# Moving loads, lookups and one second layer between the chunks of a two-layer CIN recommender kernel

## The chip, the cores and the metric

One NeuronCore of a Trainium2 chip runs the whole kernel. Its engines work side by side and meet at semaphores: TensorE (PE in the profile) multiplies, VectorE (DVE) and ScalarE (ACT) do elementwise work, GpSimd (POOL) issues the gathers from the embedding tables, SyncE (SP) issues nearly all other DMAs. The metric is the device time in microseconds of one execution, as the median of several runs.

## What is computed

For 1024 samples, 39 ids each pick a row of 16 numbers from 39 tables (1,000 to 125,000 rows). On the resulting `x0[b, 39, 16]` two CIN layers work, and their sums go with 16 dense features through a small MLP:

```python
e = stack([tbl_f[ids[:, f]] for f in range(39)])         # [B, 39, 16]
x = e
for W in (W0, W1):                                       # W0 [128, 39*39], W1 [128, 128*39]
    inter = (x[:, :, None, :] * e[:, None, :, :]).reshape(B, last * 39, 16)
    x = einsum('bid,hi->bhd', inter, W)
    outs.append(x.sum(axis=-1))                          # [B, 128] each
h = concatenate(outs + [dense_ctx], axis=-1)             # [B, 272]
h = relu(h @ W_top1 + b1); h = relu(h @ W_top2 + b2)     # 512, then 256 wide
y = h @ W_top3
```

The first layer needs every product of two fields. The second is only wanted summed over the 16 positions, so the kernel forms, for each sample, the inner products of `x1` with the fields (a "gram" of 128 x 40) and multiplies those with W1.

## The kernel before

**Chunks and tiles.** 32 chunks of 32 samples each; four chunks are a tile of 128 samples. The constant `CHUNKS` is 4, `ALL` is 32. In chunk number `c`, `k, s = divmod(c, CHUNKS)`.

**What one chunk does.**
- GpSimd gathers table rows into `emb` (L395), 4 fields of 32 samples in one gather, so ten gathers for 39 fields. `emb` has eight buffers (`EMB_SLOTS`); for chunk `c` it waits until chunk `c - 8` has been stored (L391).
- SP stores `emb` to a scratch in DRAM (`store`, L306), waits until it has landed, and loads it back in the layouts that the products need: six "front" loads (`load`, L318), four "back" loads and four "turned" ones (`load_rest`, L322). `items` has four slots.
- VectorE multiplies (`multiply(c, 0)` needs the front loads, `multiply(c, 1)` and `(c, 2)` the back loads), transposes a small tile (`turn`) and spreads it (`diagonal`).
- TensorE sums the products with W0 in six groups of eight matmuls (`sum_pairs`, L720; group 1 waits for `multiply(c, 1)`, group 3 for `multiply(c, 2)`), adds the squares (L728) and, a chunk later, forms the gram (`gram_chunk`, L741). ScalarE copies x1 (`copy_x1`, L441) and the gram (`copy_gram`, L451) out of PSUM. TensorE's first group of chunk `c` waits for `copy_x1(c - 1)`.

**What one tile adds.** In the tile's following chunks TensorE runs the second layer (78 matmuls, L756; in the chunk with `s == 1`, between its groups 3 and 4), then `mlp1` (`s == 2`), `mlp2` and `mlp3` (`s == 3`). Between them ScalarE copies `z2`, VectorE adds the dense part (`add_hid1`, L620) and ScalarE applies the relus.

**Lookups.** In chunks 1 to 16 some of the 16 smallest tables are not gathered: TensorE multiplies a one-hot matrix, which VectorE builds by comparing the ids with row numbers (`one_hots`, L604), with the table in SBUF (`small_group`, L706). Four chunks (one "span") are looked up together, in groups of four fields: `LOOKED_UP` says how many fields for each span. VectorE sums the parts of a group (`sum_group`, L612), ScalarE stores the span's result to the scratch (`store_small`, L428), and the front loads of the span's chunks wait for that. With 16 fields looked up a chunk needs six gathers, with 8 fields eight. The groups of the first span run ahead of chunk 0; `AMID` says in which chunk the later ones run, `STORED_IN` in which chunk's pass ScalarE stores a span. The ids come to all partitions by a transfer of their own (`load_ids`).

**What sets the order.** It is written out by hand, each engine's program being one loop over the chunks, with waits where a semaphore is needed. An engine does its instructions in that order, so a wait holds all that is behind it. On SP's queue before the change, chunk `c` of 1 to 23 is: front loads of `c`, store of `c + 1` (which waits for that chunk's gathers), back and turned loads of `c`, then at some chunks ids, a piece of W1 (`load_w1`, eight pieces, four of them at the start) or the MLP's weights.

The functions that the change touches:

## Time and profile before

| what | before |
|---|---|
| median of 3 runs | 406.54 us (404.94 to 407.21) |
| the profiled execution's own time | 408.21 us |
| its span, first to last instruction | 406.4 us |
| TensorE busy | 371.8 us, 91% |
| GpSimd busy | 273.1 us, 67% |
| VectorE busy | 219.0 us, 54% |
| ScalarE busy | 91.1 us, 22% |
| mean granted TensorE clock | 0.979 |

Times in the rows are microseconds from the start of the span. The span is one execution and not one of the three runs; a time that is read from its rows is compared with 406.4. In a timeline a row is a run of like instructions: start, length, engine, line and operation, output and inputs with shapes, count, and in brackets how long the engine stood idle before it and what ended that. "SPq" and "ACTq" are the issues of DMAs on those engines' queues: the length is that of the issue, not of the transfer. A granted clock of 1.00 is 2.4 GHz, 0.50 is 1.2 GHz. GpSimd shows as busy for 0.94 us of each gather and idle for 0.3 us of issue, so seven tenths is a GpSimd that never rests.

### The profile page before, as it was taken

Reading aid. Unit: us, or ns where it says so; the run is one execution under the profiler, and the core shown is the slowest. Engines: PE = TensorE matmul, PEld = TensorE weight load, DVE = VectorE, ACT = ScalarE, POOL = GpSimd, SP = SyncE. Lnnn points to the kernel's source line nnn. Section 1 sums busy time; section 2 is a strip of 40 time slices with the busy share of each in tenths; the row PEclk is TensorE's granted clock in tenths of the full one; section 3 lists DMA queues with packets and bytes.
Section 4 is the critical chain, followed back from the end, with each engine's and each line's share of the span. In section 5 each row is a group of like instructions: output and inputs, shape, how many; then the busy total and the mean of one; then the engine's idle time right before and its main releaser. Section 6 shows DMA issues by size and latency. Waiting matters only on the chain.

```text
span 406.4 us, 10323 instructions
## 1 busy us (share of the span) xinstructions
PE 371.8 (91%) x4272; PEld 353.7 (87%) x4272; DVE 219.0 (54%) x408; ACT 91.1 (22%) x224; POOL 273.1 (67%) x270
## 2 busy tenths in 40 slices
PE   1658598699989999899999999999999999999987
PEld 1438598599989999899999999999999999999886
DVE  2974695687494955754555546553655163355000
ACT  6150021120222201321232214220422042103302
POOL 5777777777777877777777777777777777700000
PEclk9999699979999999999999999999999999999989
DMA  7876888785647672376776755645463455442000
GB/s 221 234 138 124 200 212 147 182 222 127 154 100 177 147 161 41 78 158 160 160 157 154 151 135 128 136 96 114 125 135 76 81 123 126 99 95 82 0 2 0
DMA packets 104221, 52.42 MB, mean 129 GB/s; under 512 B 73712, under 2 KB 86512, under 8 KB 104144
## 3 DMA queue, kind: packets, MB, share of 16 engines
q1 hardware_dynamic: 87916, 48.60, 48.4%
q0 software_dynamic: 8448, 2.18, 6.6%
q10 hardware_dynamic: 7812, 1.00, 1.7%
q8 instruction: 33, 0.54, 0.6%
q14 instruction: 12, 0.10, 0.1%
HBM read 47.78 MB, written 3.95 MB: 127 GB/s over the span
## 4 chain that ended last, share of the span: by engine, by line
PE 78%; POOL 11%; issue 4%; DMA 3%; DVE 2%; SPq 1%; ACT 0%; DVEq 0%
PE x_ps L720 39%; PE misc_ps L756 18%; POOL emb L395 11%; PE gram_ps L741 8%; PE x_ps L728 4%; PE misc_ps L772 3%; PE hot_bank L706 2%; DMA emb<-table_dram,rows_sb 2%; PE misc_ps L765 2%; PE misc_ps L764 2%; DVE pairs L557 1%; DMA items<-scratch 1%; PE misc_ps L779 1%; DVE hot L604 1%; PE gram_ps L802 1%
## 5 line engine op out<-in xcount | busy, mean ns | idle before, releaser
L395 POOL DMA_INDIRECT emb<-table_dram,rows_sb x264 | 271.9, 1030 | 80.4 <-issue 79.2
L720 PE MATMUL x_ps<-w,pairs 127*128 127x128 f32 x1536 | 195.6, 284 | 14.5 <-DVE pairs L557 14.5
L557 DVE TENSOR_TENSOR pairs<-items 127x512 f32<-127x512 f32 x224 | 140.9, 682 | 119.1 <-PE x_ps L728 68.2
L720 PEld LDWEIGHTS x_ps<-w,pairs 127*128 127x128 f32 x1536 | 183.9, 198 | 18.1 <-DVE pairs L557 12.5
L756 PE MATMUL misc_ps<-gram,w_sb 128*128 128x128 f32 x624 | 72.6, 279 | 1.1 <-DVE gram L627 1.1
L756 PEld LDWEIGHTS misc_ps<-gram,w_sb 128*128 128x128 f32 x624 | 71.9, 195 | 1.2 <-issue 1.2
L451 ACT COPY gram<-gram_ps 128x320 f32<-128x320 f32 x126 | 45.7, 456 | 40.2 <-PE misc_ps L765 23.8
L441 ACT COPY x_sb<-x_ps 128x512 f32<-128x512 f32 x32 | 18.7, 585 | 144.1 <-PE x_ps L728 136.5
L604 DVE TENSOR_TENSOR hot<-ids_f,row_numbers 125x1280 bf16<-125x1280 f16 (+1 forms) x56 | 38.9, 756 | 1.3 <-DMA row_numbers<-numbers_dram 1.3
L741 PE MATMUL gram_ps<-spread_e,x_sb 32*128 32x80 f32 x1024 | 36.3, 278 | 0.7 <-ACT x_sb L441 0.7
L741 PEld LDWEIGHTS gram_ps<-spread_e,x_sb 32*128 32x128 f32 x1024 | 31.5, 186 | 4.6 <-ACT x_sb L441 0.9
L706 PEld LDWEIGHTS hot_bank<-small_parts,hot 125*128 125x128 bf16 x432 | 14.5, 101 | 11.5 <-issue 8.3
L706 PE MATMUL hot_bank<-small_parts,hot 125*128 125x48 bf16 x432 | 16.3, 190 | 8.1 <-DVE hot L604 7.9
L728 PE MATMUL x_ps<-ws,pairs 64*128 64x128 f32 (+1 forms) x256 | 22.9, 297 | 0.0
L456 ACT COPY z_sb<-misc_ps 128x128 f32<-128x128 f32 x8 | 2.1, 266 | 90.4 <-PE misc_ps L756 90.4
L728 PEld LDWEIGHTS x_ps<-ws,pairs 64*128 64x128 f32 (+1 forms) x256 | 16.8, 186 | 4.0 <-issue 0.2
L575 DVE TENSOR_TENSOR spread_e<-turned,consts_sb 128x256 f32<-128x256 f32 x64 | 18.2, 324 | 0.0
L612 DVE TENSOR_REDUCE small_emb<-hot_bank 128x64 f32<-128x192 f32 x12 | 4.2, 353 | 20.2 <-PE hot_bank L706 20.2
L567 DVE STREAM_TRANSPOSE turned<-turn_in 128x256 f32<-128x256 f32 x32 | 14.0, 437 | 1.0 <-DMA turn_in<-scratch 0.9
L772 PE MATMUL misc_ps<-hid,wt_sb 128*128 128x128 f32 x112 | 13.7, 275 | 0.0
L772 PEld LDWEIGHTS misc_ps<-hid,wt_sb 128*128 128x128 f32 x112 | 13.1, 192 | 0.0
L765 PE MATMUL misc_ps<-z_sb,wt_sb 128*128 128x128 f32 x56 | 10.8, 275 | 0.0
(41 smaller groups left out, 104.2 us busy)
## 6 DMA issues: line engine op xcount, KB each, us to landing
items<-scratch SPq DMA_DIRECT2D x158, 144.0 KB
items<-scratch SPq DMA_DIRECT2D x125, 72.0 KB
emb<-table_dram,rows_sb POOLq DMA_INDIRECT x264, 6.8
turn_in<-scratch SPq DMA_DIRECT2D x128, 32.0 KB
w_sb<-w_dram SPq DMA_DIRECT2D x7, 320.0 KB
scratch<-emb SPq DMA_DIRECT2D x32, 40.0 KB
scratch<-emb SPq DMA_DIRECT2D x15, 80.0 KB
ids_f<-ids_scratch SPq DMA_DIRECT2D x2, 512.0 KB, 4.3
```

What stands on the lines that cost most here:

```text
L395: pool.indirect_dma_start(out=emb[:, e, g, :], out_offset=None, in_=table, in_offset=bass.IndirectOffsetOnAxis(ap=rows_sb[:, c, g:g + 1], ...
L441: nc.scalar.copy(x1_sb[:, c % 2].rearrange("p (u q) i -> p u (q i)", u=2), x1_ps[:].rearrange("p (u n) -> p u n", u=2)[:, :, 0:2 * H]).the ...
L451: nc.scalar.copy(dst[:, :, r], gram_ps[r][:, 0:gram_cols].rearrange("p (q j b) -> p q j b", j=J, b=SB)).then_inc(done, 1)
L557: last = nc.vector.tensor_tensor(by_block(pairs[0:QUADS, buf, at + x, :]), by_strip(items[0:QUADS, slot, FACTOR[n], :]), by_strip(items[0: ...
L604: nc.vector.tensor_tensor(hot[0:SP, at % HOTS, 0:depth[f], :], ids_f16[0:SP, id_slot(n), x:x + 1, :].to_broadcast([SP, depth[f], P]), row_ ...
L706: mm = nc.tensor.matmul(hot_ps(n)[:, at:at + PARTS * WIDTH], hot[0:SP, (n * GROUP + x) % HOTS, m, :], small_parts[0:SP, first_slot[f] + m, ...
L720: mm = nc.tensor.matmul(x1_block(q), pairs[0:QUADS, c % 2, 1 + g, q * P:(q + 1) * P], w0[0:QUADS, g, :], start=(g == 0 and q % 2 == 0), st ...
L728: mm = nc.tensor.matmul(x1_block(q), pairs[rows, c % 2, 0, q * P:(q + 1) * P], ws[rows, :], start=False, stop=(c + 1 < ALL), skip_group_ch ...
L741: mm = nc.tensor.matmul(gram_ps[r][:, q * J * SB:(q + 1) * J * SB], x1_sb[rows, c % 2, q, :], spread_e[rows, c % SPREADS, q].rearrange("p ...
L756: mm = nc.tensor.matmul(misc_ps[:, 0:P], w1_sb[:, n, :], gram[:, j, :], start=(n == 0), stop=(n == FIELDS - 1))
L765: mm = nc.tensor.matmul(at, wt1_sb[:, 1, m * P:(m + 1) * P], z2_sb[:], start=False, stop=True)
L772: mm = nc.tensor.matmul(misc_ps[:, m * P:(m + 1) * P], wt2_sb[:, n, m * P:(m + 1) * P], hid1[:, n, :], start=(n == 0), stop=(n == M1 - 1))
```

## The change

- SP: in chunks 1 to 4 the store of the next chunk goes behind the back loads (chunks 1 to 3) or behind the back and turned loads (chunk 4); from chunk 5 on it stays between front and back loads. `load_rest` is split into `load_back` and `load_turned`.
- W1: no piece is loaded at the start; three pieces go behind chunk 0's loads, one each behind chunks 1 to 3, two behind chunk 4. The second span's ids are loaded behind chunk 0's loads instead of behind chunk 1's store.
- Row numbers: instead of a 576 KB transfer, 18 more columns of `consts` and one VectorE copy with a broadcast.
- Lookups: sixteen fields for chunks 5 to 8 and eight for chunks 9 to 12 (before: eight and sixteen). The second span's four groups run in chunks 0 to 3 and are stored in ScalarE's pass of chunk 4; one group runs in chunk 5 instead of two, none in chunk 4.
- TensorE: the first tile's second layer runs behind chunk 4's products instead of inside chunk 5; for that, the gram of chunk 3 is formed in the middle of chunk 4, and ScalarE copies it there.
- VectorE: `sum_group` and `add_hid1` move between `turn` and the third products.

```diff
-LOOKED_UP = (SMALL, SMALL // 2, SMALL, SMALL)
+LOOKED_UP = (SMALL, SMALL, SMALL // 2, SMALL)
...
-AMID = {1: (4,), 2: (5,), 4: (6,), 5: (7, 8), 6: (9,), 8: (10,), 9: (11, 12), 10: (13,)}
-STORED_IN = {3: 1, 7: 2, 11: 3}
+EARLY = CHUNKS
+AMID = {0: (4,), 1: (5,), 2: (6,), 3: (7,), 5: (8,), 6: (9,), 8: (10,), 9: (11, 12), 10: (13,)}
+LOOKED_UP_AT = ((2, 4), (4,))
+STORED_IN = {4: 1, 7: 2, 11: 3}
...
 STORES_AHEAD = range(1, 24)
+STORED_AFTER = {1: 2, 2: 2, 3: 2, 4: 3}
...
-W1_AFTER = range(1, 5)
+W1_AFTER = {0: range(0, 3), 1: range(3, 4), 2: range(4, 5), 3: range(5, 6), 4: range(6, 8)}
...
@@ SP @@
-                if n == 1:
-                    sp.dma_start(row_numbers[:].rearrange("p m b -> p (m b)"), numbers).then_inc(row_numbers_loaded, 16)
...
-            for n in range(W1_PIECES // 2):
-                load_w1(n)
             for c in range(ALL):
                 if c <= STORES_AHEAD.start or c > STORES_AHEAD.stop:
                     store(c)
-                if c == 1:
+                load(c)
+                stored_after = STORED_AFTER.get(c, 1) if c in STORES_AHEAD else 0
+                if stored_after == 1:
+                    store(c + 1)
+                load_back(c)
+                if stored_after == 2:
+                    store(c + 1)
+                load_turned(sp, c)
+                if c == 0:
                     sp.wait_ge(ids_stored, 16)
                     load_ids(1)
-                load(c)
-                if c in STORES_AHEAD:
+                if stored_after == 3:
                     store(c + 1)
-                load_rest(c)
                 if c in LOAD_IDS:
                     load_ids(LOAD_IDS[c])
-                if c in W1_AFTER:
-                    load_w1(W1_PIECES // 2 + c - W1_AFTER.start)
+                for n in W1_AFTER.get(c, ()):
+                    load_w1(n)
...
@@ ScalarE @@
-                if c >= 2:
+                if c >= 2 and c != EARLY + 1:
                     for r in range(BANKS):
                         copy_gram(c - 2, r)
-                if c + 1 == ALL:
+                if c in (EARLY, ALL - 1):
                     for r in range(BANKS):
                         copy_gram(c - 1, r)
...
@@ VectorE @@
             dve.wait_ge(consts_loaded, 16)
+            nc.vector.tensor_copy(row_numbers[:], consts_sb[:, C_NUMBERS:C_ALL, None].to_broadcast([P, C_ALL - C_NUMBERS, P])
+                                  ).then_inc(row_numbers_ready, 1)
...
-                    for n in range(3):
-                        multiply(c + 1, n)
-                        if n == 0 and amid:
-                            sum_group(amid[0])
-                        if n == 1:
-                            turn(c + 1)
+                    multiply(c + 1, 0)
+                    multiply(c + 1, 1)
+                    turn(c + 1)
+                    if CHUNKS <= c < ALL - 2 and c % CHUNKS == 2:
+                        if c // CHUNKS == 1:
+                            dve.wait_ge(dense_copied, 2 * M1)
+                        add_hid1(c // CHUNKS - 1)
+                    if amid:
+                        sum_group(amid[0])
+                    multiply(c + 1, 2)
                     diagonal(c + 1)
                     for n in amid[1:]:
                         one_hots(n)
                         sum_group(n)
-                if CHUNKS <= c < ALL - 2 and c % CHUNKS == 2:
-                    if c // CHUNKS == 1:
-                        dve.wait_ge(dense_copied, 2 * M1)
-                    add_hid1(c // CHUNKS - 1)
...
@@ TensorE @@
                     sum_pairs(c, g)
-                    if g in (2, 4) and g // 2 <= len(AMID.get(c, ())):
-                        small_group(AMID[c][g // 2 - 1])
-                    if k >= 1 and s == 1 and g == 3:
-                        if k == 1:
-                            pe.wait_ge(w1_loaded, 16 * W1_PIECES)
+                    if c == EARLY and g == 3:
+                        gram_chunk(c - 1)
+                    if g in LOOKED_UP_AT[c == 0][0:len(AMID.get(c, ()))]:
+                        small_group(AMID[c][LOOKED_UP_AT[c == 0].index(g)])
+                    if k >= 2 and s == 1 and g == 3:
                         second_layer(k - 1)
...
-                if 1 <= c < ALL - 1:
+                if c == EARLY:
+                    pe.wait_ge(w1_loaded, 16 * W1_PIECES)
+                    second_layer(0)
+                elif 1 <= c < ALL - 1:
                     gram_chunk(c - 1)
```

## Rows read from the trace of the kernel before

**Rows 1.** The page's slices: busy tenths in 40 slices of 10.2 us.
```profile
PE   1658598699989999899999999999999999999987
...
POOL 5777777777777877777777777777777777700000
```

**Rows 2.** The page's chain that ended last: share of the span by line.
```profile
PE x_ps L720 39%; PE misc_ps L756 18%; POOL emb L395 11%; PE gram_ps L741 8%; PE x_ps L728 4%; PE misc_ps L772 3%; PE hot_bank L706 2%; DMA emb<-table_dram,rows_sb 2%; PE misc_ps L765 2%; PE misc_ps L764 2%; DVE pairs L557 1%; DMA items<-scratch 1%; PE misc_ps L779 1%; DVE hot L604 1%; PE gram_ps L802 1%
```

**Rows 3.** Timeline of TensorE, chunks 4 to 7: start, us, operation, idle before.
```profile
79.14 0.41 PE L706 MATMUL hot_bank<-small_parts,hot 125*128 125x48 bf16 x10 [1.42 <-DVE hot L604]
...
81.70 5.46 PE L720 MATMUL x_ps<-w,pairs 127*128 127x128 f32 x24
...
118.50 1.13 PE L720 MATMUL x_ps<-w,pairs 127*128 127x128 f32 x8 [1.67 <-DVE pairs L557]
```

**Rows 4.** Timeline of TensorE, second layers, chunk 29 and after.
```profile
311.76 8.87 PE L756 MATMUL misc_ps<-gram,w_sb 128*128 128x128 f32 x78
...
349.87 3.84 PE L720 MATMUL x_ps<-w,pairs 127*128 127x128 f32 x32
353.54 8.87 PE L756 MATMUL misc_ps<-gram,w_sb 128*128 128x128 f32 x78
...
374.89 1.16 PE L720 MATMUL x_ps<-w,pairs 127*128 127x128 f32 x8
...
387.56 10.50 PE L756 MATMUL misc_ps<-gram,w_sb 128*128 128x128 f32 x78 [1.09 <-DVE gram L627]
```

**Rows 5.** Windows of 2 us: busy by engine, granted clock, DMA share, GB/s.
```profile
82.00:84.00 2.00, 2.00 (x11) 2.00 (x11) 1.26 (x3) 0.00 (x0) 1.60 (x2) 0.50 0.46 97
388.00:390.00 2.00, 2.00 (x11) 2.00 (x11) 0.00 (x0) 0.00 (x0) 0.00 (x0) 0.50 0.04 8
```

**Rows 6.** The page's groups: busy us, mean ns, idle before, releaser.
```profile
L395 POOL DMA_INDIRECT emb<-table_dram,rows_sb x264 | 271.9, 1030 | 80.4 <-issue 79.2
```

**Rows 7.** Waits of GpSimd: us in total, times, longest us.
```profile
POOL emb L395 <- DMA scratch<-emb: 0.9, 3, 0.3
```

**Rows 8.** Timeline of GpSimd: gather 33, last gathers of chunks 29 to 31.
```profile
48.42 1.50 POOL L395 DMA_INDIRECT emb<-table_dram,rows_sb  x1 [0.31 <-issue]
...
329.62 0.94 POOL L395 DMA_INDIRECT emb<-table_dram,rows_sb  x1 [0.31 <-issue]
...
342.72 0.94 POOL L395 DMA_INDIRECT emb<-table_dram,rows_sb  x1 [0.30 <-issue]
...
355.62 0.94 POOL L395 DMA_INDIRECT emb<-table_dram,rows_sb  x1 [0.30 <-issue]
```

**Rows 9.** Timeline of SP's queue: issues for chunk 4 and chunk 29.
```profile
60.75 2.79 SPq L279 DMA_DIRECT2D items<-scratch  x6
67.61 1.51 SPq L303 DMA_DIRECT2D scratch<-emb  x2
...
334.99 1.04 SPq L303 DMA_DIRECT2D scratch<-emb  x2
338.27 4.33 SPq L279 DMA_DIRECT2D items<-scratch  x10
```

**Rows 10.** Timeline of VectorE: products of chunk 29, first products of chunk 30.
```profile
344.23 1.29 DVE L557 TENSOR_TENSOR pairs<-items 127x512 f32<-127x512 f32 x2 [5.92 <-DMA items<-scratch]
...
348.26 1.85 DVE L557 TENSOR_TENSOR pairs<-items 127x512 f32<-127x512 f32 x3
...
356.03 1.29 DVE L557 TENSOR_TENSOR pairs<-items 127x512 f32<-127x512 f32 x2 [5.45 <-DMA items<-scratch]
```

**Rows 11.** Timeline of ScalarE before the stall at 118.50.
```profile
117.25 0.63 ACT L462 ACTIVATE hid<-hid_sum 128x512 f32<-128x512 f32 x1 [5.94 <-DVE hid_sum L620]
```

**Rows 12.** Timeline of VectorE: first work, a lookup, w0's addition.
```profile
6.69 0.83 DVE L589 TENSOR_TENSOR gram<-gram,small_parts 125x640 f32<-125x640 f32 x1 [6.69 <-ACT small_parts L421]
...
10.63 3.03 DVE L604 TENSOR_TENSOR hot<-ids_f,row_numbers 125x1280 bf16<-125x1280 f16 x4 [1.33 <-DMA row_numbers<-numbers_dram]
...
27.68 0.95 DVE L648 TENSOR_TENSOR w<-w,pairs 128x768 f32<-128x768 f32 x1
```

More of the change, by code:

```diff
@@ L126, with build @@
 C_EYE = C_MASK + SB
-C_ALL = C_EYE + SMALL
-def build(nc, ids, ids_small, first_rows, table, small, depth, consts, numbers, w0a, w0b, w0_squares, w1, dense, wt1, wtd, wtd_strips, b1, wt2, b2, wt3, out):
+C_NUMBERS = C_EYE + SMALL
+C_ALL = C_NUMBERS + sum(DEPTHS)
+def build(nc, ids, ids_small, first_rows, table, small, depth, consts, w0a, w0b, w0_squares, w1, dense, wt1, wtd, wtd_strips, b1, wt2, b2, wt3, out):
     first_slot = [sum(depth[0:f]) for f in range(SMALL + 1)]
@@ L219, in build @@
         ids_copied = sem("ids_copied")
-        row_numbers_loaded = sem("row_numbers_loaded")
+        row_numbers_ready = sem("row_numbers_ready")
         small_loaded = [sem(f"small_loaded{n}") for n in range(EARLY_GROUPS)]
@@ L320, in load, with load_back @@
                 load_parts(sp, c, FRONT[0:SHARED] if c == 0 else FRONT, front_loaded)
-            def load_rest(c):
+            def load_back(c):
                 load_parts(sp, c, BACK[0:1] if c == 0 else BACK, back_loaded)
-                load_turned(sp, c)
             def load_ids(h):
@@ L487, in _ @@
             act.wait_ge(consts_loaded, 16)
-            nc.scalar.copy(eye_f16[:], consts_sb[0:SMALL, C_EYE:C_ALL]).then_inc(ids_small_ready, 1)
+            nc.scalar.copy(eye_f16[:], consts_sb[0:SMALL, C_EYE:C_NUMBERS]).then_inc(ids_small_ready, 1)
             act.wait_ge(ids_small_loaded, 16)
@@ L598, in one_hots @@
                 if n == 0:
-                    dve.wait_ge(row_numbers_loaded, 16)
+                    dve.wait_ge(row_numbers_ready, 1)
                 for x in range(GROUP):
@@ L867, in constants @@
         c[p, C_MASK + p % ROWS // WIDTH] = 1
-    c[0:SMALL, C_EYE:C_ALL] = np.eye(SMALL)
-    return c
-def row_numbers():
-    import numpy as np
-    numbers = np.concatenate([np.arange(SP * d).reshape(SP, d) for d in DEPTHS], axis=1)
-    r = np.zeros((P, sum(DEPTHS), P), np.float16)
-    r[0:SP] = numbers[:, :, None]
-    return r.reshape(P, sum(DEPTHS) * P)
+    c[0:SMALL, C_EYE:C_NUMBERS] = np.eye(SMALL)
+    c[0:SP, C_NUMBERS:C_ALL] = np.concatenate([np.arange(SP * d).reshape(SP, d) for d in DEPTHS], axis=1)
+    return c
 def pair_fields():
@@ L950 @@
         "consts": constants(),
-        "numbers": row_numbers(),
         "w0a": w0a,
@@ L971 @@
     build(nc, *[aps[n] for n in ("ids", "ids_small", "first_rows", "table", "small")], depth,
-          *[aps[n] for n in ("consts", "numbers", "w0a", "w0b", "w0_squares", "w1", "dense",
+          *[aps[n] for n in ("consts", "w0a", "w0b", "w0_squares", "w1", "dense",
                                  "wt1", "wtd", "wtd_strips", "b1", "wt2", "b2", "wt3")], out)
```

## The prediction

> **What bounds the kernel now.** I read the page's slices first: TensorE is busy in nine tenths or more of nearly every slice from about 85 us on, so what it does not use lies before that; GpSimd stands at seven tenths right up to 356 us [rows 1]. The chain of waits says the same by line: 11% of the span is the gathers on GpSimd (L395), which in its list all lie before 62 us, the rest nearly all TensorE's products [rows 2]. So there are two regimes in order, and TensorE's timeline shows the seam [rows 3]: chunk 4's lookup still waits 1.42 us, and the 24 products behind it, at 81.70, take 5.46 us where 32 undisturbed ones take 3.84 [rows 4]; the granted clock from 82 to 84 us is 0.50, the 1.2 GHz level [rows 5]. After that one stall stands out, 1.67 us at 118.50, and it returns once, a tile later.
>
> The view that decides is the third, the gathers. GpSimd waits for nothing but its own issue (79.2 of 80.4 us idle, 0.3 us a gather) and 0.9 us in all for stores [rows 6, 7]. It is a chain of 264 gathers whose last begins at 355.62, whatever the other engines do [rows 8]. Chunks 17 to 31 need ten each: from the last of chunk 29 (329.62) to the last of chunk 31 (355.62) 26.0 us, 13 a chunk. TensorE needs a tile of four chunks between two second layers, 311.76 to 353.54, 10.4 a chunk [rows 4]. So TensorE closes in on the gathers as the end nears. How near is it already? For chunk 29 SP stores at 334.99, when the rows have landed, and issues the first loads at 338.27 [rows 9]. VectorE's first step for it starts at 344.23, after 5.92 us of waiting for the load, and its third ends at 348.26 + 1.85 = 350.11 [rows 10]. TensorE's first four groups there run from 349.87 to the second layer at 353.54, some 0.92 us each [rows 4]; the fourth needs VectorE's third step and begins near 352.6. The slack is 352.6 − 350.1 = 2.5 us. For chunk 31: from the last gather's start to VectorE's first step it took 14.6 us for chunk 29 and 13.3 for chunk 30 (342.72 to 356.03), so its first group could start at 355.62 + 14 + 1.3 = 370.9 against 374.89: 4 us of slack.
>
> **The change part by part.** *Stores behind the second loads.* In chunk 4 SP issues the first loads at 60.75, stands before store(5) until 67.61 and issues the second loads only behind its 1.51 us, at 69.2 [rows 9]. Behind the first loads' 2.79 us they can go at 63.6, 5.6 us sooner, and VectorE's second step and TensorE's second group with them. In chunks 1 to 3 two stores (some 1 us) change places with four loads (1.7 us). What is queued behind comes later by at most that: the stores, which GpSimd does not feel since its buffers are eight chunks deep, and the four turned loads, which are small and wanted after the second products.
>
> *First second layer in front of chunk 5.* 78 products, 8.87 us by the row [rows 4], leave chunk 5 and stand behind chunk 4; chunk 3's product with x1 moves one place up with its four ScalarE copies. Chunk 4's last 24 products ended at 87.2. With the second loads 5.6 us sooner, its lookup gone to chunk 3 (about 1 us) and no half-clock stretch (2.5 us; these overlap in part), it ends near 80, and the layer near 89, about where chunk 5 began, with the layer done: 9 us of lead. What stands against it: chunk 5's rows now need the eighth lookup group, which VectorE sums behind chunk 4's turn, and ScalarE's four stores after that; I put the first loads 3 us later than before. The second layer covers that; without this cover those 3 us show. It also needs all of W1, whose last two pieces SP now issues behind chunk 4.
>
> *W1 and row numbers.* Four pieces of W1 (1.28 MB) and the row_numbers transfer (0.58 MB) leave the first 20 us, where chunk 0 gains 1 to 2 us. Three pieces and the doubled id transfer, 1.5 MB, go behind chunk 0's loads and ahead of chunk 1's store. SP is free there while it waits for gathers; the transfers cost chunk 1 between nothing and, at the 240 GB/s of the best slices, 6 us; I take 2, about what chunk 0 gains.
>
> *add_hid1 and the lookup's sum.* The stall at 118.50 has its cause on ScalarE: the relu waits 5.94 us for VectorE's addition, which comes after all of chunk 7's products, and copy_x1, which TensorE needs, stands behind the relu [rows 11]. The addition now goes ahead of the lookup's sum and the third products: both stalls go, 3.3 us more of lead. Queued behind its wait are those third products, which TensorE wants three groups later.
>
> Lead before the end: about 12 us. **What takes it back.** The number of gathers does not change: two fewer in each of chunks 5 to 8, two more in each of 9 to 12, 264 again. The last one stays where it is, so all lead above 2.5 us turns into TensorE waiting at chunks 28 and 29. Idleness has a price: behind the waits before 81.70, 24 products lost 2.5 us; the last second layer, behind short waits, takes 10.50 us where one takes 8.87, 1.6 lost, with the clock at 0.50 from 388 to 390 [rows 3 to 5]; the lone 1.67 us at 118.50 cost nothing. Bounds 0 and 2.5; I take 1.6, as the work behind chunk 29's wait is such a second layer.
>
> *The new copy.* The row numbers become one VectorE copy of 2304 elements a partition, behind consts. The trace has no such copy: at the lookups' rate (4 of 1280 in 3.03 us) it is 1.4 us, at that of w0's addition (768 in 0.95 us) 2.9 us [rows 12]. VectorE's first work starts at 6.69 [rows 12], so for VectorE it is hidden. But it runs from about 3.5 us, beside the first gathers, and a gather beside VectorE's work is longer: 1.50 us at 48.42 where the plain one is 0.94 [rows 8]. What is lost at the head of this chain comes back at its end. Bounds 0 and 2.9; I take 0.5, that row's surcharge.
>
> The Trainium skill, "SBUF — State Buffer", section "SBUF: two separate sides", states that while VectorE runs a two-port operation, such as an fp32 copy within SBUF, GpSimd cannot write its descriptors at all. No row here shows such a copy; by that rule the chain would lose the copy's whole length, which is rival (c).
>
> **Sum**, against the profiled execution's span of 406.4: −2.5 (the slack there is) + 1.6 (clock) + 0.5 (copy) = −0.4. That execution's own time was 408.21, 1.8 above its span; the median of the runs, 406.54, lies 1.7 below that. Applied to the median: 406.1 us. About 0.5%, 2 us, is what a measurement here can tell from no change.
>
> **Rivals.** (a) The tail gives its slack whole: the wait at chunk 29 leaves the clock at 2.4 GHz, or its loads come as fast as chunk 30's (1.3 us sooner). Then −2.5 to −4, where chunk 31's slack is next: 402.5 to 404. For it: 118.50. Against: chunks 28 and 29 would hold several waits in a row. 20%. (b) The gathers speed up and do not bind. They lose 271.9 − 264 × 0.94 = 24 us to surcharges [rows 6, 8]; should the moved lookups give half of it back, the 12 us of lead stand: 394.5. Against: VectorE's work only moves. 7%. (c) Slower: the copy holds GpSimd's first gather for its full length. Place: 3.5 us, in front of gather 1; price up to 2.9, so −2.5 + 1.6 + 2.9 = +2.0, and +2.9 with the dearer clock loss: 408.5 to 409.4. It decides from 0.9 us on, where the sum turns positive. For it: the chain of gathers has no gap to absorb it. Against: the one surcharge row I have is 0.56. 17% for +2 and more; the Trainium skill's rule above speaks for this one. (d) The change does not give its lead, since the 1.5 MB ahead of chunk 1 or the late eighth lookup group eats it. As long as 2.5 of the 12 us are left the end is the same, so it lies within the forecast.
>
> **How the numbers follow.** Forecast, within 2 us of before (404.5 to 408.6): 56%. Faster 27%, (a) and (b); slower 17%, (c). The range leaves out (b) and the outer ends of (a) and (c): 403 to 409.
>
> **What would show it.** Right: the second layer between chunks 4 and 5, no TensorE wait from there to chunk 27, none at chunks 7 and 11; the last gather at 355.6 to 357; TensorE waiting for VectorE, and VectorE for loads, at chunks 28 and 29; a granted clock of 0.50 near 350. Wrong: a last gather before 354 or after 358, or no idle TensorE between 325 and 355.

## The result, and the profile after

The changed kernel took 404.07 us (median of 20 runs, 400.64 to 408.11) against 406.92 us for the kernel before (20 runs, 404.94 to 409.70) on the same chip, 2.85 us or 0.7% less. The ratio is 0.9908 with a 95% interval of 0.9887 to 0.9929: faster by 0.7 to 1.1%. The ratios here and below leave out the runs that are over 1.5% above the fastest of their kernel, while the medians are over all runs; left out are five of these twenty, five of twelve with W1 at the start, three and two of twelve with the early layer and with both layers moved on the kernel before, and one of twelve with the old order. The profiled execution took 407.21 us (span 405.4, mean granted clock 0.975) and is among the longest of the twenty, so it shows an end that is worse than most. Its span is only 1.0 us below the 406.4 of before.

The page first. The rows are the busy tenths of TensorE and GpSimd in 40 slices, then the chain that ended last by line, then the gathers' group (busy, mean ns, idle before).

```profile
PE   1749599999999999999999999999999998899987
POOL 5777777777777777777777777777777777710000
...
POOL 62%; issue 19%; PE 13%; DMA 3%; SPq 1%; DVE 0%; ACT 0%; DVEq 0%
...
L403 POOL DMA_INDIRECT emb<-table_dram,rows_sb x264 | 272.6, 1032 | 80.3 <-issue 80.0
```

In the kernel before, the chain was TensorE's and the gathers held 11% of it, all early [rows 2]. Now GpSimd holds 62% and its issues most of another 19%: the chain runs on GpSimd up to chunk 29 and only then crosses to TensorE. The gathers themselves are the same: 272.6 us busy against 271.9 [rows 6]. The two weak slices of TensorE at the right of its row (88) are where it waits for them.

TensorE's timeline: the first second layer, the start of chunk 5, chunk 7, the second layer of tile 5, chunk 29 and the last layer (start, us, operation, idle before).

```profile
83.98 8.97 PE L766 MATMUL misc_ps<-gram,w_sb 128*128 128x128 f32 x78
92.80 2.84 PE L730 MATMUL x_ps<-w,pairs 127*128 127x128 f32 x24
...
112.63 1.13 PE L730 MATMUL x_ps<-w,pairs 127*128 127x128 f32 x8 [0.74 <-ACT x_sb L449]
...
304.61 8.87 PE L766 MATMUL misc_ps<-gram,w_sb 128*128 128x128 f32 x78
...
344.40 1.16 PE L730 MATMUL x_ps<-w,pairs 127*128 127x128 f32 x8 [1.61 <-DVE pairs L565]
346.76 5.49 PE L730 MATMUL x_ps<-w,pairs 127*128 127x128 f32 x24 [1.20 <-DVE pairs L565]
352.04 9.30 PE L766 MATMUL misc_ps<-gram,w_sb 128*128 128x128 f32 x78
...
386.48 10.57 PE L766 MATMUL misc_ps<-gram,w_sb 128*128 128x128 f32 x78 [1.10 <-DVE gram L635]
```

The second layer of tile 5 stands at 304.61 where it stood at 311.76 [rows 4]. This start is the best single ruler in these traces: from there the undisturbed way to the end is always the same. I call 311.76 minus this start the *lead*: 7.15 us here. Of it, almost all is gone 47 us later: the next second layer starts at 352.04 against 353.54, a lead of 1.5. Before, the two starts are 41.78 us apart, here 47.43; the difference of 5.65 is nearly all in the waits of 1.61 and 1.20 and the 24 products that take 5.49 instead of 2.9 us.

The reason for the 5.49 is in the windows (busy by engine, then granted clock, DMA share, GB/s).

```profile
346.00:348.00 2.00, 1.24 (x6) 1.24 (x7) 2.00 (x5) 0.00 (x0) 1.70 (x2) 0.52 0.25 22
348.00:350.00 2.00, 2.00 (x11) 2.00 (x11) 1.35 (x4) 0.00 (x0) 1.40 (x2) 0.50 0.50 49
352.00:354.00 2.00, 2.00 (x16) 2.00 (x15) 0.00 (x0) 0.00 (x0) 1.39 (x3) 0.77 0.30 81
```

Behind the two waits the granted clock stands at 1.2 GHz, the level of [rows 5], until after 352 us.

What TensorE waits for there is a chain GpSimd, SP, VectorE. Timelines of GpSimd (last gather of chunk 29, last of all), SP (store and first loads of chunk 29) and VectorE (its first products).

```profile
329.79 0.95 POOL L403 DMA_INDIRECT emb<-table_dram,rows_sb  x1 [0.30 <-issue]
356.25 0.95 POOL L403 DMA_INDIRECT emb<-table_dram,rows_sb  x1 [0.30 <-issue]
```

```profile
332.80 1.05 SPq L310 DMA_DIRECT2D scratch<-emb  x2
337.23 4.33 SPq L286 DMA_DIRECT2D items<-scratch  x10
```

```profile
343.05 1.29 DVE L565 TENSOR_TENSOR pairs<-items 127x512 f32<-127x512 f32 x2 [7.75 <-DMA items<-scratch]
```

The gathers stand where they stood: 329.79 against 329.62, the last at 356.25 against 355.62 [rows 8]. But SP could store chunk 29 at 332.80, 3.01 us behind the start of its last gather; in the kernel before it was 5.37 us (329.62 to 334.99) [rows 8, 9]. VectorE waits 7.75 us for the loads against 5.92 [rows 10].

At the head, GpSimd's first two gathers and VectorE's new copy:

```profile
3.75 1.65 POOL L403 DMA_INDIRECT emb<-table_dram,rows_sb  x1 [0.28 <-POOL rows_sb L390]
6.38 0.96 POOL L403 DMA_INDIRECT emb<-table_dram,rows_sb  x1 [0.16 <-issue]
```

```profile
3.91 1.36 DVE L639 CAST row_numbers<-consts_sb 128x2304 f16<-128x2304 f32 x1 [3.91 <-DMA consts_sb<-consts_dram]
```

The copy takes 1.36 us, and the gather beside it 1.65 us instead of 1.09; it ends 0.13 us after the copy.

### The profile page after: what moved, and what is told of

It reads as the page before. It is cut to its first block, busy times and chain, and to the rows that moved or that the text cites. A ratio compares the mean times of both kernels' runs of the same rounds, so it can differ in the third digit from the quotient of the medians.

```text
span 405.4 us, 10323 instructions
## 1 busy us (share of the span) xinstructions
PE 374.1 (92%) x4272; PEld 355.9 (88%) x4272; DVE 221.2 (55%) x409; ACT 90.4 (22%) x224; POOL 273.8 (68%) x270
## 4 chain that ended last, share of the span: by engine, by line
POOL 62%; issue 19%; PE 13%; DMA 3%; SPq 1%; DVE 0%; ACT 0%; DVEq 0%
POOL emb L403 62%; PE misc_ps L766 5%; PE x_ps L730 5%; PE gram_ps L751 1%; DMA items<-scratch 1%; DMA scratch<-emb 1%; SPq L286 1%; DMA emb<-table_dram,rows_sb 1%; PE gram_ps L812 1%; DMA first_sb<-first_rows_dram 0%; PE x_ps L738 0%; PE misc_ps L782 0%; PE x_ps L800 0%; PE x_ps L797 0%; POOL rows_sb L390 0%
## 5 line engine op out<-in xcount | busy, mean ns | idle before, releaser
L403 POOL DMA_INDIRECT emb<-table_dram,rows_sb x264 | 272.6, 1032 | 80.3 <-issue 80.0
L730 PE MATMUL x_ps<-w,pairs 127*128 127x128 f32 x1536 | 196.8, 286 | 11.9 <-DVE pairs L565 11.2
L464 ACT COPY z_sb<-misc_ps 128x128 f32<-128x128 f32 x8 | 2.1, 266 | 93.1 <-PE misc_ps L766 93.1
L782 PE MATMUL misc_ps<-hid,wt_sb 128*128 128x128 f32 x112 | 13.7, 275 | 0.0
L774 PE MATMUL misc_ps<-gram,wt_sb 128*128 128x128 f32 x56 | 10.8, 275 | 0.0
```

The costliest lines, as they stand in the source:

```text
L403: pool.indirect_dma_start(out=emb[:, e, g, :], out_offset=None, in_=table, in_offset=bass.IndirectOffsetOnAxis(ap=rows_sb[:, c, g:g + 1], ...
L730: mm = nc.tensor.matmul(x1_block(q), pairs[0:QUADS, c % 2, 1 + g, q * P:(q + 1) * P], w0[0:QUADS, g, :], start=(g == 0 and q % 2 == 0), st ...
L782: mm = nc.tensor.matmul(misc_ps[:, m * P:(m + 1) * P], wt2_sb[:, n, m * P:(m + 1) * P], hid1[:, n, :], start=(n == 0), stop=(n == M1 - 1))
```

## The experiments

Each is the kernel before or the kernel after with one edit. Ratios are to the kernel before on the same chip. "Lead" is taken as above, from one profiled execution each.

**Do the gathers bind?** Two runs leave out one gather in each of chunks 17 to 24, so the chain ends some 10 us sooner; the edit is the same in both kernels.

```diff
+FEWER = range(17, 25)
...
                 for g in range(gathers[c]):
+                    if g == 5 and c in FEWER:
+                        continue
```

In the kernel before:

> The kernel before, which leaves out one gather (the sixth) in each of chunks 17 to 24, eight in all, so that GpSimd's chain ends some 10 us sooner; those rows stay what an earlier chunk left. Theory 1: the kernel before does not wait for its gathers, so nothing changes: ratio 0.998 to 1.002. Rival (the gathers already cost the kernel before something): 2 us or more less, ratio under 0.995.

Measured: 406.58 us, ratio 0.9984 (0.996 to 1.0008), with the last gather at 345.91: nothing changes, as theory 1 had it.

In the kernel after:

> The changed kernel with the same eight gathers left out. Theory 1: the lead of TensorE, 7.2 us at chunk 28 by the trace, now reaches the end: about 7 us less than before, ratio 0.981 to 0.984, with no TensorE wait at chunks 28 and 29 and no fall of the clock there. Theory 2 (TensorE sets the end): the same as the changed kernel, ratio 0.990 to 0.993.

Measured: 401.02 us, ratio 0.9855 (0.9825 to 0.9885), below the interval of the change itself. TensorE's timeline of this run, second layers of tiles 5 to 7:

```profile
307.00 8.87 PE L769 MATMUL misc_ps<-gram,w_sb 128*128 128x128 f32 x78
348.78 8.87 PE L769 MATMUL misc_ps<-gram,w_sb 128*128 128x128 f32 x78
...
382.79 8.95 PE L769 MATMUL misc_ps<-gram,w_sb 128*128 128x128 f32 x78 [1.09 <-DVE gram L638]
```

The first two are 41.78 us apart, as before the change; there is no wait at chunks 28 and 29 and no half clock. So the chain of gathers costs the kernel before at most 0.4% and the changed kernel some 0.5% (0.9908 to 0.9855). The spread says the same: the six runs lie between 400.25 and 403.09 us, while eleven of the changed kernel's twenty lie above 403.09; in the kernel before, the spread stays (404.72 to 408.21 with fewer gathers). So, as far as six runs show, the gathers account for most of the changed kernel's long executions. The gain is a little less than expected; the lead in this profile was 4.8 us, not the 7.15 on which the expectation rested.

**Which part gives the lead?** First VectorE's order alone, in the kernel before (add_hid1 and the lookup's sum ahead of the third products):

```diff
-                    for n in range(3):
-                        multiply(c + 1, n)
...
+                    multiply(c + 1, 0)
+                    multiply(c + 1, 1)
+                    turn(c + 1)
...
+                        add_hid1(c // CHUNKS - 1)
+                    if amid:
+                        sum_group(amid[0])
+                    multiply(c + 1, 2)
```

> The kernel before with one part of the change alone: VectorE's order (add_hid1 and the sum of a lookup between turn and the third products). Theory 1 (the gathers set the end from chunk 28 on, and the kernel before had 2.5 to 4 us of slack against them): the two stalls at chunks 7 and 11, 3.3 us, go, a lead of about 3 us is all that the tail can use, so this part alone brings about as much as the whole change, 2.5 to 3.5 us less than before, ratio 0.991 to 0.994. Theory 2 (TensorE sets the end throughout, each part of the change brings its own share, and the second layer's place is the larger one): clearly less than the whole change, 1 to 2 us, ratio 0.995 to 0.998.

Measured: 403.02 us, ratio 0.989 (0.9858 to 0.9922): as fast as the whole change. Lead 6.0 us (tile 5's layer at 305.77), no wait at chunk 29, 0.20 us at chunk 31. No TensorE stall is left at chunks 7 and 11, and ScalarE's relu at chunk 7, which waited 5.94 us [rows 11], finds the sum ready:

```profile
108.57 0.66 ACT L462 ACTIVATE hid<-hid_sum 128x512 f32<-128x512 f32 x1
```

The run moves the addition and the lookup's sum together; they were not tried singly.

Then the changed kernel with VectorE's old order:

> The changed kernel with VectorE's order of before (add_hid1 behind the whole of the next chunk's products, a lookup's sum behind the first). Theory 1: the stalls of 1.7 us at chunks 7 and 11 come back, the lead of some 7 us falls to 3.7, still about what the tail can use: ratio 0.990 to 0.995. Theory 3 (VectorE's order alone is what brings the gain, the other parts bring nothing of their own): ratio 0.997 to 1.001.

Measured: 406.41 us, ratio 1.0001 (0.9963 to 1.0039), lead 0.2 us. Theory 1, by which a gain was to be left, missed; the ratio is the one of theory 3, that the order alone brings the gain. TensorE's timeline shows what the old order does here:

```profile
72.67 0.36 PE L716 MATMUL hot_bank<-small_parts,hot 125*128 125x48 bf16 x8 [1.81 <-DVE hot L612]
...
116.68 1.89 PE L730 MATMUL x_ps<-w,pairs 127*128 127x128 f32 x8 [3.12 <-ACT x_sb L449]
```

The stall at chunk 7 is not the 1.67 us of before but 3.12: TensorE arrives earlier and waits longer for the same late addition. What the layer in front of chunk 5 gave is paid back there and, by 1.81 us, at chunk 3's lookup.

And the changed kernel with the first second layer back in chunk 5, all else changed:

```diff
-                if c == EARLY:
-                    pe.wait_ge(w1_loaded, 16 * W1_PIECES)
-                    second_layer(0)
-                elif 1 <= c < ALL - 1:
+                if 1 <= c < ALL - 1:
```

> The changed kernel with the first second layer back inside chunk 5 and chunk 3's gram back behind chunk 4. Theory 1: TensorE's lead shrinks to some 3 us, which is about what the tail can use, so the time stays that of the changed kernel: ratio 0.989 to 0.994. Theory 2 (the second layer's place is what brings the gain): most of the gain is gone, ratio 0.996 or more.

Measured: 406.1 us, ratio 1.0006 (0.9978 to 1.0034), lead -0.65 us: theory 1 missed, and theory 2, that the layer's place is what brings the gain, has the ratio. TensorE's timeline and SP's, chunk 5:

```profile
88.82 1.66 PE L730 MATMUL x_ps<-w,pairs 127*128 127x128 f32 x8 [3.04 <-DVE pairs L565]
92.11 3.78 PE L730 MATMUL x_ps<-w,pairs 127*128 127x128 f32 x16 [1.62 <-DVE pairs L565]
```

```profile
81.77 2.81 SPq L286 DMA_DIRECT2D items<-scratch  x6
```

Chunk 5's first loads go out at 81.77 us, where they went at 73.30 before: they need the lookups' result in the scratch, and SP waits for that. Without the layer in front, TensorE waits for them, 4.7 us in two pieces. In the changed kernel the loads are nearly as late (79.61), but TensorE is busy with the layer until 92.80.

The layer in front of chunk 5 and the order together, without the rest of the change (stores, W1, row numbers, lookups as before):

```diff
+EARLY = (CHUNKS,)
...
+                if c in EARLY:
+                    if k == 1:
+                        pe.wait_ge(w1_loaded, 16 * W1_PIECES)
+                    second_layer(k - 1)
+                elif 1 <= c < ALL - 1:
```

> The kernel before, with VectorE's new order and the first second layer in front of chunk 5, and nothing else of the change (stores, weights, row numbers, lookups as before). Theory 1 (the rest of the change costs some 6 us of lead): tile 5's second layer at 298 to 301 us, a lead of 11 to 14 us over the kernel before's 311.76; the gathers then bind from chunk 28 on, so the time gains little on the order alone: ratio 0.983 to 0.989, with a wait of 3 to 8 us in front of chunk 29 or 31. Rival (the early layer gives nothing where chunk 5's loads come on time, since the layer only takes the place of a wait that is not there): tile 5's layer at 305 to 307 us, ratio 0.988 to 0.991.

Measured: 407.02 us, ratio 1.000 (0.997 to 1.003). Lead 5.2 us (tile 5's layer at 306.60, as the rival has it); the ratio fits neither. In TensorE's timeline:

```profile
84.09 8.97 PE L757 MATMUL misc_ps<-gram,w_sb 128*128 128x128 f32 x78
...
100.31 0.89 PE L707 MATMUL hot_bank<-small_parts,hot 125*128 125x48 bf16 x18 [1.68 <-DVE hot L605]
```

The layer stands as early as in the changed kernel (84.09, 83.98). But chunk 5 still holds two lookups, and with the layer gone from its middle TensorE runs into them: 1.68 us of waiting. Why the time is worse than with the order alone, at nearly its lead, this trace does not say: its own execution, 404.18 us, is the second fastest of 12, and the others were not traced.

The ratios of these runs, set side by side ("other parts" are the stores, W1, the ids, the row numbers and the lookups):

| | early layer, old order | new order, layer in chunk 5 | new order, early layer |
|---|---|---|---|
| without the other parts | not run | 0.989 | 1.000 |
| with the other parts | 1.0001 | 1.0006 | 0.9908 |

With the new order in place, the early layer alone costs what the order brings, and so do the other parts alone; together they cost nothing that shows. Without the order they bring nothing. So the gain is the order's, and the early layer pays for the other parts. That it is the moved lookups among them which the early layer needs is what the traces suggest (4.7 us of waiting without the layer, 1.68 without the move); they were not tried singly.

**Where do W1's pieces cost?** The changed kernel with four pieces at the start again and one behind each of chunks 1 to 4:

```diff
-W1_AFTER = {0: range(0, 3), 1: range(3, 4), 2: range(4, 5), 3: range(5, 6), 4: range(6, 8)}
+W1_AFTER = {1: range(4, 5), 2: range(5, 6), 3: range(6, 7), 4: range(7, 8)}
...
+            for n in range(W1_PIECES // 2):
+                load_w1(n)
             for c in range(ALL):
```

> The changed kernel, but SyncE issues the first four of the eight second-layer weight pieces again before chunk 0, and the last four one each behind chunks 1 to 4, as in the kernel before. Theory 1 (three pieces between chunk 0's and chunk 1's stores push chunk 1 back, and this is most of the 6 to 7 us of lead that the rest of the change costs): chunk 1's first group leaves TensorE at about 41 to 42 us instead of 43.83, the second layer of tile 5 comes 2 to 4 us earlier (301 to 303 us against 304.61), ratio to the kernel before 0.985 to 0.990. Rival (the weights' place does not matter; the lead goes to the lookups of chunks 0 to 3 and to chunk 5's late first loads): chunk 1 stays at 43 to 44 us, tile 5's layer at 304 to 307 us, ratio 0.990 to 0.992.

Measured: 405.97 us, ratio 0.9925 (0.9885 to 0.9965). The median is hardly under the 406.55 of the kernel before on that chip; the ratio is that of the changed kernel within the noise. Chunk 1's first group left at 42.97 us against 43.83, between the two theories; tile 5's layer stood at 302.91, as the first one has it, but the time did not follow. Chunk 0 started later here, so the distance between the first groups of chunks 0 and 1 is the fairer measure (the changed kernel, then this run):

```profile
30.66 7.00 PE L730 MATMUL x_ps<-w,pairs 127*128 127x128 f32 x40 [4.69 <-DVE pairs L565]
...
43.83 2.07 PE L730 MATMUL x_ps<-w,pairs 127*128 127x128 f32 x8 [3.54 <-DVE pairs L565]
```

```profile
32.51 6.08 PE L732 MATMUL x_ps<-w,pairs 127*128 127x128 f32 x40 [6.65 <-DVE pairs L567]
...
42.97 1.16 PE L732 MATMUL x_ps<-w,pairs 127*128 127x128 f32 x8 [1.52 <-DVE pairs L567]
```

It is 13.17 us there and 10.46 here. In all seven profiles with the pieces behind chunk 0 it is 12.6 to 13.7, in all seven with four pieces at the start 10.2 to 11.2. So the three pieces behind chunk 0 do push chunk 1 back, by some 2.5 us. Chunk 29:

```profile
345.69 1.81 PE L732 MATMUL x_ps<-w,pairs 127*128 127x128 f32 x8 [3.55 <-DVE pairs L567]
348.06 5.21 PE L732 MATMUL x_ps<-w,pairs 127*128 127x128 f32 x24 [0.56 <-DVE pairs L567]
353.11 8.87 PE L768 MATMUL misc_ps<-gram,w_sb 128*128 128x128 f32 x78
```

A lead of 8.85 us became a longer wait and the same half clock; the next layer stands at 353.11, 0.4 us ahead of the kernel before. Whether this reaches the lead at tile 5 stays open: 8.85 lies within what the changed kernel and its variants with the new order and the early layer show (4.8 to 9.6).

**The copy.** Doubled (a second copy of the same elements into a buffer that is still unused):

```diff
+            nc.vector.tensor_copy(pairs[:, 0]..., consts_sb[:, C_NUMBERS:C_ALL, None].to_broadcast(...)
+                                  ).then_inc(spare_ready, 1)
+            dve.wait_ge(spare_ready, 1)
```

> The changed kernel with a second copy of the row numbers' length right behind the first, into a buffer that nobody reads yet. If a copy holds the gather that runs beside it until the copy ends (gather 1 took 1.65 us and ended 0.13 us behind the copy's end), gather 1 ends some 1.4 us later, the whole chain and the last gather shift by 1.4 us, and the kernel takes 1.4 us more than the changed one, ratio 0.994 to 0.997. If a copy only lengthens a gather by a surcharge, the shift is 0.5 us or less, and the time is that of the changed kernel. If the gathers do not set the end, the time is that of the changed kernel whatever the shift.

Measured: 403.74 us, ratio 0.9942 (0.991 to 0.9973). The third gather starts at 8.47 us against 7.65, so the second copy costs the head of the chain 0.82 us; the last starts at 355.75 against 356.25. The ratio lies at the edge of the first theory's range, but the shift of the chain's end from which that range came is not there.

Taken away (row numbers by a DMA again):

```diff
+                if n == 1:
+                    sp.dma_start(row_numbers[:].rearrange("p m b -> p (m b)"), numbers).then_inc(row_numbers_ready, 16)
...
-            nc.vector.tensor_copy(row_numbers[:], consts_sb[:, C_NUMBERS:C_ALL, None].to_broadcast([P, C_ALL - C_NUMBERS, P])
-                                  ).then_inc(row_numbers_ready, 1)
```

> The changed kernel with the row numbers loaded by a transfer, as before, and no VectorE copy. The first gather takes 1.1 us again instead of 1.5 to 2.2, the chain of gathers ends 0.5 to 1 us sooner. Theory 1: the kernel takes that much less than the changed one, ratio 0.988 to 0.990. Theory 2: TensorE sets the end, the lookups ahead of chunk 0 come later by the transfer, ratio 0.991 or more.

Measured: 401.37 us, ratio 0.9891 (0.9841 to 0.9941). The first gather takes 1.09 us again, yet the last one starts at 357.82, later than with the copy. The ratio is the one of theory 1, but the chain of gathers did not end sooner, from which it was to come. The intervals of the ratio with no copy, one and two overlap: the copy's price cannot be seen in the time.

**Filling the wait.** The changed kernel with tile 6's second layer also moved, from chunk 29 to behind chunk 28, where the wait stands:

```diff
-EARLY = CHUNKS
+EARLY = (CHUNKS, ALL - CHUNKS)
```

> The changed kernel with the same trick once more at the other end: the second layer of tile 6 runs behind chunk 28's products, with chunk 27's gram in the middle of chunk 28, instead of inside chunk 29. Theory 1 (TensorE waits for gathers at chunk 29 and then loses time to the half clock): the layer fills that wait, the fall of the clock near 346 us is gone, and chunk 31's rows are what binds next: 1 to 3 us less than the changed kernel, ratio to before 0.983 to 0.989. Theory 2 (TensorE's work sets the end): the order of the same work does not matter, ratio 0.989 to 0.993.

Measured: 401.15 us (399.65 to 403.65), ratio 0.9878 (0.9831 to 0.9925). TensorE's timeline:

```profile
302.14 8.87 PE L766 MATMUL misc_ps<-gram,w_sb 128*128 128x128 f32 x78
340.44 8.97 PE L766 MATMUL misc_ps<-gram,w_sb 128*128 128x128 f32 x78
349.25 5.52 PE L730 MATMUL x_ps<-w,pairs 127*128 127x128 f32 x48
...
368.04 2.08 PE L730 MATMUL x_ps<-w,pairs 127*128 127x128 f32 x8 [2.51 <-DVE pairs L565]
```

The waits of chunk 29 are gone and with them the half clock (the 48 products take 5.52 us); 2.51 us of waiting come back at chunk 31. This is the fastest complete kernel here by its median, but its interval reaches into that of the change, so a gain over it is not shown.

The same move on top of the kernel before with the order alone:

> The kernel before, with VectorE's new order and the last but one second layer behind chunk 28, the first second layer left inside chunk 5. Theory 1 (with the order alone there is hardly a wait in front of chunk 29, so the layer behind chunk 28 moves the wait only): as with the order alone, 0.986 to 0.990, a wait of up to 2 us at chunk 31. Rival (the layer's place in chunk 29 itself costs VectorE or ScalarE a stall): 0.981 to 0.985.

Measured: 402.8 us, ratio 0.990 (0.9866 to 0.9934), as expected: no wait at chunk 29 to fill, 0.34 us at chunk 31.

And with both layers moved:

> The kernel before, with VectorE's new order, the first second layer in front of chunk 5 and the last but one second layer behind chunk 28 (where the wait for the gathers stands), nothing else of the change. Theory 1 (what is left after the order is the gathers' end alone): the wait in front of chunk 29 is filled by the layer, a wait of 2 to 4 us stays in front of chunk 31, the clock stays whole to the tail: 398 to 401 us, ratio 0.980 to 0.986. Rival (the lead is lost again to chunk 31's wait whatever fills chunk 29's): as with the order alone, 0.987 to 0.990.

Measured: 406.48 us, ratio 0.9989 (0.9954 to 1.0023): missed. Lead 2.7 us only, and no wait at chunks 29 or 31, so the gathers did not bind in the profiled execution (404.13 us, the second fastest of 12); what the early layer loses at chunk 5's lookups (1.71 us here) it loses in this kernel too.

## Why the prediction was right or wrong

The 404.07 us lies in the range of 403 to 409, but the likeliest case, no change within 2 us, did not come: the kernel is faster, by about what rival (a) gave (402.5 to 404), which had 20%. That the range holds it is in part luck: it was drawn wide enough to take in most of (a).

One sum holds for all the profiles. The span is the start of tile 5's second layer plus the rest, and the rest is 93.1 us in each of the four executions without a wait for gathers and with a whole last layer (the change with eight gathers fewer, with the layer in chunk 5, with the old order, and the kernel before with the order and both layers: 93.1 to 93.3). In the kernel before it is 94.64, the difference being the last layer at half clock. "Given back" is the rest minus 94.64; the net is the change of the span from 406.4.

| kernel | lead | given back | net span | last gather | ratio |
|---|---|---|---|---|---|
| after | 7.15 | 6.15 | -1.0 | 356.25 | 0.9908 |
| before, 8 gathers fewer | 1.0 | 0.0 | -1.0 | 345.91 | 0.9984 |
| after, 8 gathers fewer | 4.8 | -1.5 | -6.3 | 344.64 | 0.9855 |
| after, late layer too | 9.6 | 2.6 | -7.0 | 355.44 | 0.9878 |
| after, copy twice | 6.5 | 3.2 | -3.3 | 355.75 | 0.9942 |
| after, numbers by DMA | 4.9 | 2.3 | -2.6 | 357.82 | 0.9891 |
| after, W1 at the start | 8.85 | 8.45 | -0.4 | 358.16 | 0.9925 |
| after, layer in chunk 5 | -0.65 | -1.55 | -0.9 | 353.43 | 1.0006 |
| after, old order | 0.2 | -1.5 | -1.7 | 359.14 | 1.0001 |
| before, order | 6.0 | 0.6 | -5.4 | 353.12 | 0.989 |
| before, order, late layer | 2.8 | 1.0 | -1.8 | 357.42 | 0.990 |
| before, order, early layer | 5.2 | 1.2 | -4.0 | 354.54 | 1.000 |
| before, order, both layers | 2.7 | -1.4 | -4.1 | 353.11 | 0.9989 |

A caution is in the table itself. "Order" and "order, late layer" are the same program until chunk 28, and their leads are 6.0 and 2.8; "order, early layer" and "order, both layers" likewise, with 5.2 and 2.7. The kernel before and its run with eight gathers fewer, the same program until chunk 17, are 1.0 apart. So one execution's lead says no more than some 3 us either way, and only the ratios decide.

Step by step:

- **The gathers take over at the end: right.** Shown by the pair of runs with eight fewer. The chain ends at the same place; in front of chunks 28 and 29 TensorE waits for VectorE, VectorE for loads, as forecast.
- **A lead of 12 us: mis-sized, 7.15.** Its first term, 9 us at chunk 5, measured 92.80 against 88.81 + 8.87 = 97.68, that is 4.9. I had the layer starting near 80; it started at 83.98, because chunk 4 began at 76.53 instead of 72.82. The lateness begins at chunk 1 (43.83 against 41.24). The step that I set to zero, three W1 pieces and the id transfer ahead of chunk 1 against a gain of chunk 0, was not zero: chunk 0's first group started at 30.66 against 30.51, so there was no gain, and chunk 1 lost 2.6. The run with W1 at the start shows the three pieces as the cause of that; what else holds chunk 4 back is open.
- **The order, 3.3 us: mechanism right, its weight missed.** In the profile of the change it gave 0.6 from the start of chunk 5 to the next second layer (43.42 to 42.84, the layer's 8.87 taken out) and 1.7 from there to the one after; 0.74 us of the stall at chunk 7 is left. But alone it brings the whole gain (0.989, some 4.5 us, its interval reaching down to 3.2), and undone it costs it (1.0001, with 3.12 us of stall at chunk 7). I gave it a quarter of the lead, and counted the stalls at the length they had before, not at the length they have when TensorE comes early.
- **Chunk 5's loads 3 us later, covered by the layer: right in kind.** They go 6.3 us later (79.61 against 73.30), and the layer covers them; without it they show as 4.7 us of waiting and the gain is gone.
- **Slack of 2.5 us at chunk 29: mis-sized.** I took the loads of chunk 29 as bound to the chain of gathers with the delay of one execution. The delay from the last gather's start to the store was 5.37 us there and 3.01 after the change. It is not chance alone: for this chunk it is 4.1 to 5.6 in the six profiles of the kernel before and its variants, and 2.9 to 3.9 in the eight of the changed kernel and its variants; averaged over chunks 25 to 31, 4.2 to 4.7 and 3.0 to 3.9. So something in the change lets the rows land sooner; what does was not settled. With 3.01 the slack is some 2.4 us more; faster loads were one of the two ways of rival (a).
- **Clock loss of 1.6: 2.6 in the 24 products** (5.49 against the 2.92 of 24 elsewhere), about the upper bound given, in the profiled execution. In the runs with the copy doubled or without the copy there was one wait in front of chunk 29's second layer, of 1.42 or 1.63 us, and the 24 products behind it took 3.34 or 3.29: hardly a loss. This is what separates the forecast from rival (a). Those two executions took 404.94 and 405.59 us, against 407.21 with both waits and the loss. That the changed kernel's executions near 402 us are those without the loss is not shown: no profile of it shows such an execution.
- **The copy, 0.5: right at the head of the profiled execution**, the second gather starting at 6.38 against 5.87 in the trace of before. Rival (c)'s mechanism exists (last section), but its price is not found again at the end.

The sum for the span was -0.4 and measured -1.0; that it came so near is partly luck. The lead was too big by 5 us, which had no effect, since lead beyond the slack is given back; the slack was too small by 2.4 and the clock's loss by 1.0, and these two work against each other. The error that mattered was to take one execution's end, that of the kernel before, for every execution and for the changed kernel too.

## What to carry to other kernels

A stall's length in the profile holds for the schedule that it was read from: before a lead is added up, each later wait is to be counted again as if its engine came early. Parts of a schedule change can each cost time and together cost none, so undo each part in the changed kernel and also do each alone; here the simplest part alone, an order on VectorE, bought what the whole change bought. Where a second chain is within a few microseconds of the end, read its slack from several executions, and do not take it that the change leaves it as it is.

## What the runs showed of the hardware

What the copy costs the first gather depends on how the two start. In the changed kernel the gather starts 0.16 us ahead of the copy. In its run with eight gathers fewer the copy comes first (timelines of GpSimd and VectorE):

```profile
3.69 2.25 POOL L406 DMA_INDIRECT emb<-table_dram,rows_sb  x1 [0.28 <-POOL rows_sb L391]
6.95 1.37 POOL L406 DMA_INDIRECT emb<-table_dram,rows_sb  x1 [0.16 <-issue]
```

```profile
3.62 1.36 DVE L642 CAST row_numbers<-consts_sb 128x2304 f16<-128x2304 f32 x1 [3.62 <-DMA consts_sb<-consts_dram]
```

Here the gather ends at 5.94, 0.96 us after the copy's end at 4.98: the length of a plain gather (0.94), as if it stood still until the copy was done. The second gather is 1.1 us late, where it was 0.5 late when the gather came first. Three more executions show the copy first, by 0.10 to 0.24 us, with gathers of 2.09 to 2.22 us. With the copy doubled it is first by only 0.04 us, and the gather takes 1.51 us, as in the first case. The Trainium skill, "SBUF — State Buffer", section "SBUF: two separate sides", says that the port pair which VectorE and GpSimd share is an exclusive lock: between a GpSimd operation and a VectorE operation in a two-port mode, whichever starts first gets it for the whole instruction, and the other blocks. The executions with the copy first by 0.07 us or more agree; where the gather came first it did not hold the copy back (1.36 us either way).

The granted clock after a wait is not decided by the wait's length alone: the last second layer stands behind a wait of 1.1 us in every profile, and took 8.95 us in some (eight gathers fewer; late layer too) and 10.57 in others (the change; the order alone). The end of the chain of 264 gathers moved between 353.1 and 359.1 us over the kernels with that count, without a pattern by edit; what moves it was not settled.
